# Mixture of experts computed in a second pass over rows routed into per-expert slots

**Trace summary.** How to read it: one execution, slowest core, us unless ns; L and a number is a source line. 1 busy time by engine, 2 the same in 40 slices (tenths; PEclk the granted TensorE clock), 3 DMA queues, 4 the chain that set the end, 5 groups by cost and what they waited for, 6 DMA issues and landing times.

```text
span 1158.4 us, 18065 instructions
## 1 busy us (share of the span) xinstructions
PE 1055.9 (91%) x5670; PEld 780.1 (67%) x5670; DVE 816.6 (70%) x1895; ACT 426.6 (37%) x1282; POOL 272.7 (24%) x293
## 2 busy tenths in 40 slices
PE   6677989989898999989899998989999898998998
PEld 5464767667676766767676675767667686766666
DVE  4476876958677695877869587785958778694732
ACT  1324352524425252342525244252523425252321
POOL 0103131221313123131312313131131313122221
PEclk9887999999999999999999999999999999999999
DMA  9330000000000000000000000000000000000000
GB/s 363 130 127 2 19 1 25 1 17 7 0 23 0 23 0 5 18 0 23 0 23 0 9 13 0 23 0 23 0 5 18 0 23 0 10 0 2 5 5 6
DMA packets 13254, 27.43 MB, mean 24 GB/s; under 512 B 3424, under 2 KB 9760, under 8 KB 12576
## 3 DMA queue, kind: packets, MB, share of 16 engines
q1 hardware_dynamic: 13216, 26.94, 6.6%
HBM read 24.84 MB, written 2.10 MB: 23 GB/s over the span
## 4 chain that ended last, share of the span: by engine, by line
PE 49%; DVE 30%; issue 13%; ACT 6%; DVEq 1%; POOL 1%; DMA 0%; ACTq 0%; SPq 0%; POOLq 0%
DVE q_rotary L1202 10%; PE ps_y L795 9%; DVE conv L1305 8%; PE ps_g L772 7%; PE ps_u L772 6%; PE ps L667 5%; ACT probs L893 3%; PE ps L658 3%; PE ps L728 3%; DVE gu L1373 2%; PE ps L743 2%; PE ps_t L785 2%; PE ps L609 2%; DVE probs L1218 2%; PE ps L633 1%
## 5 line engine op out<-in xcount | busy, mean ns | idle before, releaser
L1052 POOL TENSOR_TENSOR h<-gu,e_w 128x384 f32<-128x384 f32 x128 | 107.3, 839 | 507.6 <-DVE gu L1377 507.6
L772 PE MATMUL ps_g<-w_sb,xnT 128*128 128x384 f32 x480 | 185.4, 510 | 20.2 <-DVE gu L1377 19.2
L795 PE MATMUL ps_y<-w_sb,hT 128*128 128x256 f32 x768 | 191.3, 390 | 0.6 <-ACT hT L979 0.6
L772 PE MATMUL ps_u<-v_sb,xnT 128*128 128x384 f32 x480 | 174.4, 486 | 0.0
L795 PEld LDWEIGHTS ps_y<-w_sb,hT 128*128 128x128 f32 x768 | 143.4, 194 | 25.7 <-ACT hT L979 0.8
L972 ACT ACTIVATE g_th<-ps_g 128x384 f32<-128x384 f32 x120 | 58.2, 485 | 253.1 <-PE ps_u L772 253.1
L1202 DVE TENSOR_TENSOR q_rotary<-ps,c_sb 32x512 f32<-32x512 f32 (+1 forms) x192 | 133.0, 693 | 9.9 <-ACT qT L884 4.5
L772 PEld LDWEIGHTS ps_g<-w_sb,xnT 128*128 128x128 f32 x480 | 86.3, 196 | 76.4 <-DVE gu L1377 35.8
L772 PEld LDWEIGHTS ps_u<-v_sb,xnT 128*128 128x128 f32 x480 | 91.4, 190 | 64.0 <-issue 0.6
L1305 DVE SCALAR_TENSOR_TENSOR conv<-xpad,p_sb,conv 128x128 f32<-128x128 f32 (+1 forms) x288 | 132.6, 527 | 0.0
L1373 DVE SCALAR_TENSOR_TENSOR gu<-g_th,ps_g 128x384 f32<-128x384 f32 x120 | 66.0, 550 | 93.0 <-ACT g_th L972 92.5
(11 more groups left out here) (158 smaller groups left out, 1530.2 us busy)
## 6 DMA issues: line engine op xcount, KB each, us to landing
w_sb<-w SPq DMA_DIRECT2D x2, 3072.0 KB, 17.6
ctx_sb<-ctxT SPq DMA_DIRECT2D x16, 256.0 KB, 2.7
v_sb<-v SPq DMA_DIRECT2D x1, 3072.0 KB, 18.1
x_in<-xt SPq DMA_DIRECT2D x16, 128.0 KB, 2.1
x_res<-xt SPq DMA_DIRECT2D x16, 128.0 KB, 2.0
w_sb<-w_o SPq DMA_DIRECT2D x1, 2048.0 KB, 8.7
out<-x SPq DMA_DIRECT2D x16, 128.0 KB, 1.7
win_sb<-w_in SPq DMA_DIRECT2D x1, 1160.0 KB, 11.1
```

Of the source, the lines that this page charges most:

```text
L772: ins = mm(bank[:, 0:GW], xnT[:, 2, c, :], w[:, c, g * GW:(g + 1) * GW], start=(c == 0), stop=(c == DC - 1))
L795: ins = mm(ps_y[:, 0:D], hT[:, g % 2, c, :], w2_sb[:, g * GC + c, :], start=(g == 0 and c == 0), stop=(g == G - 1 and c == GC - 1))
L1052: gp.tensor_tensor(h[:, g % 2, :].rearrange("p (e f) -> p e f", e=EG), gu[:, g % 2, :].rearrange("p (e f) -> p e f", e=EG), e_w[:, g * EG: ...
```

**Starting point.**

| | before |
|---|---|
| median of 3 runs | 1158.49 us (1156.94 to 1158.8) |
| span of the profiled execution | 1158.4 us |
| busy PE (TensorE matmul) | 1055.9 us, 91% |
| busy PEld (TensorE weight load) | 780.1 us, 67% |
| busy DVE (VectorE) | 816.6 us, 70% |
| busy ACT (ScalarE) | 426.6 us, 37% |
| busy POOL (GpSimd) | 272.7 us, 24% |
| HBM read, written | 24.84 MB, 2.10 MB |
| chain that ended last | PE 49%, DVE 30%, issue 13%, ACT 6% |

**Reference program.**

```python
x = x + _L0_xattn_ref(_layernorm(x), ctx, seg, ...)   # 16 heads, keys within 8 of the row's segment
x = x + _L0_attn_ref(_layernorm(x), ...)              # projections, conv over 4 taps, scan, out-projection
x = x + _L0_ffn_ref(_layernorm(x), ...)

def _moe(x, wg, w1, v1, w2):                          # E=32, K=8, H=256, F=96
    scores = softmax(x @ wg.T)
    weights, idx = top_k(scores, 8); weights = weights / weights.sum(-1)
    h = silu(xs @ w1[e]) * (xs @ v1[e])               # for each row and each of its 8 experts
    return sum over its experts of weight * (h @ w2[e])
```

**Patch.** The main loop keeps attention, scan and, of the experts, the gating; two closing turns shrink accordingly. Per tile, GpSimd writes each row (its 256 values, its 32 expert weights and its row number, 1,160 bytes) to device memory 8 times, by 8 indirect transfers, one for each chosen expert, into that expert's slab; the slot is first_row + how many rows the expert has so far, counted by two small products. The tile's result before the experts goes to sum 0. After the loop a table of 160 blocks is computed on chip (which expert, which first row), the tails of the slabs are filled with rows that go to a spare row, and 160 blocks of 128 rows run, eight to a loop body: loaded from the slots, transposed, gate and up products with the block's expert (chosen by a register), down product, weight applied, and added to one of four sums in device memory by an indirect accumulating transfer. Each sum's next transfer waits for its last. Then the four sums are loaded, added and stored.

```diff
+BLOCKS = 160
...
+UNROLL = 8
+ACCS = 4
...
+ORDER = ["kv", "trm", "lg", "trb", "qc", "kt", "qup0", "bc", "qup1", "xp", "pos", "z", "conv0", "sc0", "sc1", "rc0",
+         "conv1", "conv2", "rc1", "decay", "pt0", "conv3", "cth", "pt1", "xh", "pv", "scan", "ln1", "scanT", "so",
+         "ln3", "wide", "ao", "ln2"]
 
...
+            def keep(t):
+                sp.wait_ge(x2_ready, t + 1)
+                sp.dma_start(sums[0][bass.ts(t, P), :], x2[:]).then_inc(x2_stored, 16)
...
+            sp.wait_ge(tab_ready, 1)
+            sp.wait_ge(sent, T * 8 * 16)
+            for half in range(2):
+                rows = table_values(sp, fill_row, half * E // 2, E // 2, SPARE)
+                for row in rows:
+                    sp.dma_start(slots[bass.ds(row, P), :], x_fill[:]).then_inc(s_tail, 16)
+            sp.wait_ge(s_tail, 16 * (E + 1))
+            sp.wait_ge(tab_ready, 4)
+
+            def rows_of(i):
+                rows = table_values(sp, block_row, i * UNROLL, UNROLL, SPARE)
+                for u in range(UNROLL):
+                    if not (isinstance(i, int) and i == 0):
+                        sp.wait_ge(added[u % ACCS], 16 * (2 * i - 1 + u // ACCS))
+                    sp.dma_start(xg[:, u, :], slots[bass.ds(rows[u], P), :]).then_inc(in_loaded[u], 16)
+
+            blocks(sp, rows_of)
+
+            def pieces(r, k):
+                return sums[r][0:N, :].rearrange("(p k a) d -> p k (a d)", p=P, k=PIECES)[:, k, :]
+
+            for r in range(ACCS):
+                sp.wait_ge(added[r], 16 * (BLOCKS // ACCS))
+            for k in range(PIECES):
+                reuse(sp, s_store, 16 * (k - SLOTS + 1))
+                for r in range(ACCS):
+                    sp.dma_start(part[:, k % SLOTS, r, :], pieces(r, k)).then_inc(in_loaded[k % SLOTS], 16)
+                if k >= SLOTS - 1:
+                    store_piece(k - SLOTS + 1)
+            for k in range(PIECES - SLOTS + 1, PIECES):
+                store_piece(k)
+            sp.wait_ge(s_store, 16 * PIECES)
...
+            def positions(t):
+                pe.wait_ge(gate_step, t * GATE + 3)
+                reuse(pe, counted, t)
+                if isinstance(t, int) and t == 0:
+                    pe.wait_ge(s_pad, 7)
+                mm(ps_y[:, 0:E], const("ones"), so_far[:], start=True, stop=False)
+                mm(ps_y[:, 0:E], const("before"), chosen[:], start=False, stop=True).then_inc(pos_done, 1)
...
+            def xt(i, j, u):
+                pe.wait_ge(in_loaded[u % UNROLL], 16 * (i + 1 + u // UNROLL))
+                if not (isinstance(j, int) and j < 2):
+                    pe.wait_ge(xt_copied, j - 1)
+                for c in range(DC):
+                    ins = nc.tensor.transpose(ps[:, u % 2, c * P:(c + 1) * P], xg[:, u % UNROLL, c * P:(c + 1) * P],
+                                              ident)
+                ins.then_inc(xt_done, 1)
+
+            def gate_up(j, u, e):
+                pe.wait_ge(xt_copied, j + 1)
+                if not (isinstance(j, int) and j < 2):
+                    pe.wait_ge(h_done, j - 1)
+                for c in range(DC):
+                    ins = mm(ps[:, 2 + u % 2, 0:2 * F], xgT[:, u % 2, c, :], wv_sb[:, c, bass.ds(e, 1), :],
+                             start=(c == 0), stop=(c == DC - 1))
+                ins.then_inc(gu_done, 1)
+
+            def h_transpose(j, u):
+                pe.wait_ge(h_done, j + 1)
+                if not (isinstance(j, int) and j < 1):
+                    pe.wait_ge(ht_copied, j)
+                nc.tensor.transpose(ps_t[0:F, 0:P], h[:, u % 2, :], ident).then_inc(ht_done, 1)
+
+            def down(j, u, e):
+                pe.wait_ge(ht_copied, j + 1)
+                if not (isinstance(j, int) and j < 2):
+                    pe.wait_ge(y_copied, j - 1)
+                mm((ps_g, ps_u)[u % 2][:, 0:D], hT[:, u % 2, :], w2_sb[:, bass.ds(e, 1), :], start=True, stop=True)\
+                    .then_inc(y_down, 1)
+
+            def expert_blocks(i):
+                first = isinstance(i, int) and i == 0
+                last = isinstance(i, int) and i > 0
+                j = i * UNROLL
+                e = table_values(pe, block_e, j, UNROLL if last else UNROLL + 2, E - 1)
+                if first:
...
+                    if not (last and u + 3 >= UNROLL):
+                        xt(i, j + u + 3, u + 3)
+                    if not (last and u + 2 >= UNROLL):
+                        gate_up(j + u + 2, u + 2, e[u + 2])
+                    if not (last and u + 1 >= UNROLL):
+                        h_transpose(j + u + 1, u + 1)
+                    down(j + u, u, e[u])
+
+            blocks(pe, expert_blocks)
...
+            def xt(j, u):
+                act.wait_ge(xt_done, j + 1)
+                if not (isinstance(j, int) and j < 2):
+                    act.wait_ge(gu_done, j - 1)
+                fn(xgT[:, u % 2, :, :], ps[:, u % 2, 0:D].rearrange("p (c t) -> p c t", c=DC), ACT.Copy)\
+                    .then_inc(xt_copied, 1)
+
+            def gate_tanh(j, u):
+                act.wait_ge(gu_done, j + 1)
+                if not (isinstance(j, int) and j < 2):
+                    act.wait_ge(gsilu_done, j - 1)
+                fn(g_th[:, u % 2, :], ps[:, 2 + u % 2, 0:F], ACT.Tanh, scale=0.5).then_inc(gth_done, 1)
+
+            def y_copy(i, j, u):
+                act.wait_ge(y_down, j + 1)
+                act.wait_ge(pick_done, j + 1)
+                if not (isinstance(i, int) and i == 0 and u < ACCS):
+                    act.wait_ge(added[u % ACCS], 16 * (2 * i + u // ACCS))
+                fn(y_out[:, u % ACCS, :], (ps_g, ps_u)[u % 2][:, 0:D], ACT.Copy, scale=w_pick[:, u % 4:u % 4 + 1])\
+                    .then_inc(y_copied, 1)
+
...
+            def send(t):
+                reuse(pool, sent, t * 8 * 16)
...
+                gp.tensor_tensor(so_far[:], so_far[:], chosen[:], ALU.add).then_inc(counted, 1)
+                for k in range(8):
+                    gp.indirect_dma_start(out=slots, out_offset=bass.IndirectOffsetOnAxis(ap=row8_u[:, k:k + 1], axis=0),
+                                          in_=x_row[:], in_offset=None).then_inc(sent, 16)
...
+            def add_rows(i):
+                for u in range(UNROLL):
+                    pool.wait_ge(y_copied, i * UNROLL + u + 1)
+                    if not (isinstance(i, int) and i == 0 and u < ACCS):
+                        pool.wait_ge(added[u % ACCS], 16 * (2 * i + u // ACCS))
+                    stand_alone(pool)
+                    r = u % ACCS
+                    gp.indirect_dma_start(out=sums[r],
+                                          out_offset=bass.IndirectOffsetOnAxis(
+                                              ap=xg[:, u, XW:XW + 1].bitcast(U32), axis=0),
+                                          in_=y_out[:, r, :], in_offset=None, compute_op=ALU.add).then_inc(added[r], 16)
+
+            blocks(pool, add_rows)
+            for k in range(PIECES):
+                pool.wait_ge(in_loaded[k % SLOTS], 16 * (BLOCKS // UNROLL + ACCS * (1 + k // SLOTS)))
+                gp.tensor_tensor(part[:, k % SLOTS, 2, :], part[:, k % SLOTS, 2, :], part[:, k % SLOTS, 3, :], ALU.add)\
+                    .then_inc(pair_added, 1)
...
+            def gate(i, j, u):
+                dve.wait_ge(in_loaded[u % UNROLL], 16 * (i + 1 + u // UNROLL))
+                if not (isinstance(j, int) and j < 4):
+                    dve.wait_ge(y_copied, j - 3)
+                v.scalar_tensor_tensor(pick[:], const("expert_no"), block_ef[:, bass.ds(j, 1)],
+                                       xg[:, u % UNROLL, D:XW], ALU.is_equal, ALU.mult,
+                                       accum_out=w_pick[:, u % 4:u % 4 + 1]).then_inc(pick_done, 1)
+                dve.wait_ge(gth_done, j + 1)
+                v.scalar_tensor_tensor(g_th[:, u % 2, :], g_th[:, u % 2, :], 1.0, ps[:, 2 + u % 2, 0:F],
+                                       ALU.add, ALU.mult).then_inc(gsilu_done, 1)
+                dve.wait_ge(gsilu_done, j + 1)
+                if not (isinstance(j, int) and j < 2):
+                    dve.wait_ge(ht_done, j - 1)
+                v.tensor_tensor(h[:, u % 2, :], g_th[:, u % 2, :], ps[:, 2 + u % 2, F:2 * F], ALU.mult)\
+                    .then_inc(h_done, 1)
+
+            def hT_copy(j, u):
+                dve.wait_ge(ht_done, j + 1)
+                if not (isinstance(j, int) and j < 2):
+                    dve.wait_ge(y_down, j - 1)
+                v.tensor_copy(hT[:, u % 2, :], ps_t[0:F, 0:P]).then_inc(ht_copied, 1)
```

More of the change, by code:

```diff
@@ L45 @@
 E, K8, F = 32, 8, 96
[L46 to L49, removed]
+N = T * P
+SLAB = N + P
+SPARE = 1 + E * SLAB
+XW = D + E
+ROW = XW + 2
+BLOCKS = 160
+UNROLL = 8
+ACCS = 4
+ACC_ROWS = N + P
+PIECES, SLOTS = 8, 6
+PW = N // P // PIECES * D
 NEG = -1e30
@@ L56 @@
           ("cos_qT", L), ("sin_qT", L), ("cos_k", R), ("sin_k", R), ("half", 1),
-          ("one", 1)]
```

(148 more changed lines are left out.)

305 lines of the change are left out of this document (148 added, 157 removed), and 3 rows, old and new, of the table ORDER.

**Predicted.** The prediction took TensorE to bound the old loop, and VectorE and the attention's hand-overs the new one. First pass 878 (63 + 780 + 35) + 15 + 352 + 30 = 1275 us; it predicted 1270, range 1160 to 1400.

**Effect.** Run time went up by 33.9%.

The changed kernel took 1551.5 us (median of 4 runs, 1547.27 to 1553.57) where the kernel before took 1158.45 us: a ratio of 1.3395, 95% interval 1.3364 to 1.3427, so 34% slower. Its profiled execution spans 1545.4 us.

The account below looks back on a forecast made before the run.

Parts of the forecast that it names:

- the first turn: First pass up to the first turn's end: 63 us, read from the old kernel.
- 15 turns of the loop: New main loop, attention and scan with gating but no dense expert products: 52 us a turn, 15 x 52 = 780.
- last tile's scan, gating and sends: End of the first pass: some 35 us for the last tile's scan and gating.
- table and tail fills: After the loop: counting, block table and tail fills, small dependent steps with a transfer of about 2 us: 15 us.
- 160 blocks: Second pass, overlapping nothing: 2.2 us for each block of 128 rows, 352 us in all.
- adding the sums, storing: Kernel's end: adding four sums of 2.1 MB and storing the result moves 10.5 MB, about 30 us.
- The prediction's reason: Loop without experts: VectorE and the attention's hand-overs bound a turn, so it won't shrink with TensorE's work; 52 us expected.
- TensorE's part: In each block: three transposes at 284 ns and products at 284, 340 (two) and 390 ns, 1.9 us.
- The allowance of 0.3 us for loop edges and waits: In each block: loop edges, register loads and waits on accumulating transfers take 1.9 us to 2.2 us.
- The strongest case for a faster kernel: Whole kernel: better overlap, 46 us a turn, blocks at 1.75 us, 788 + 12 + 280 + 25 = 1105 us; faster 0.16.

**Why the prediction was wrong.**

The direction was right (slower), the size was not: 1270 us, with a range of 1160 to 1400, against 1551.5 us.

**Main cause of the measured outcome.** The dense expert work was largely hidden beside the rest of the loop, and the second pass is hidden beside nothing. With the dense expert work alone taken out of the old kernel, and no second pass, TensorE's busy time in a turn fell from 60.3 to 41.3 us, but the turn only from 67.1 to 57.9 us, and the kernel took 979.08 us where the old one took 1161.26: 182 us is all there was to win in this loop. The changed kernel won 83.5 us by the last attention result, and after its last send it spends 494.6 us (1050.8 to 1545.4) on tables, blocks and sums, with no attention or scan left to overlap. With its sends, tail fills and blocks left out it took 1077.05 us, so these alone cost 474 us. Set beside the old kernel without dense expert work, whose span is 181.1 us shorter than the old one's, the account closes: 53.4 us more up to the last attention result, 20.1 more from the last attention result to the last send (65.0 us against the 44.9 that the other kernel needs to its end), and the 494.6; 568.1 - 181.1 = 387 us, the difference of the spans.

The prediction had this mechanism. Its sum of 1275 us came out 270 us short of the trace's 1545.4, and each term that followed the first turn was set too low:

| term | predicted, us | measured, us |
|---|---|---|
| 15 turns of the loop | 15 x 52 = 780 | 15 x 61.5 = 922.6 |
| last tile's scan, gating and sends | 35 | 65.0 |
| table and tail fills | 15 | 38.2 |
| 160 blocks | 352 | 416.5 |
| adding the sums, storing | 30 | 39.9 |

**The step that failed: a turn of the new loop at 52 us, gating included.** This term missed by 143 us, over half of the error, and put right it alone moves the sum from 1275 to 1418 us, past the upper end of the range. The second turn of the old kernel, attention and scan without gating, had been read off the trace at 54.6 us, and the forecast went below it for no measured reason. The old loop with only its dense expert work left out takes 57.9 us a turn, gating included. The new loop takes 61.4 us with neither sends nor blocks, and 61.5 with them. So 2.6 us of the miss are the guess below the row, 3.3 us what a steady turn with gating, the last addition and the store has above that second turn, 3.5 us the rest of the new loop (gating in two parts, the counting of slots, the row for sending, and their waits, not told apart), and 0.1 us the sends.

The prediction's reason, that VectorE and the attention's hand-overs bound the loop once the experts are gone, fits these runs but isn't proved by them. VectorE is busy 42.17 us of 61.44, close to its 40.23 us in the old kernel's second turn. The chain of waits from 493 to 555 us has some 26 us of VectorE's instructions, 12 us of TensorE's, and 20 us for which the profile shows no cause.

**The last tile's scan and gating, put at 35 us, missed by 30 us.** From the last attention result to the last send VectorE is busy 25.5 us of 65, TensorE 24.9, GpSimd 24.2: hardly anything overlaps, and the granted clock is 0.58. The last eight sends take 10 us of it, at the very end. The old loop without dense expert work, at a clock of 0.65, takes 44.9 us from there to its end, so 35 us was too little even without sends.

**The table and tail fills, put at 15 us, missed by 23 us.** They were priced as a chain of small steps with one transfer. SyncE's queue took 22.2 us for the 32 tail fills: 0.51 us for each, one after another, and 6.0 us in their middle to read the second half of their rows from a table. Reading the first half came before, and the last fill landed 4.2 us after its issue.

**A block, put at 2.2 us, missed by 0.4 us, 64 us in all, and by the wrong parts.** TensorE's part was put at 1.9 us by adding mean durations. But instructions overlap: undisturbed blocks follow at 1.5 us at the full clock, and at 2.82 and 2.36 us in the two blocks behind each gap in TensorE's work, where the granted clock is 0.54. The allowance of 0.3 us for loop edges and waits was the part too small. In the group of eight blocks from 1237.56 to 1258.42 us, 20.9 us long, the gap at the loop edge takes 4.0 us, the slow blocks behind it about 2.2 more than two fast ones, and waits for input loads 1.7. Letting input loads go without waiting for the sums to land brought the rhythm from 2.54 to 2.31 us, and reading the table of experts once instead of in each loop body brought it on to 1.86, where GpSimd's transfers set the pace. So table reads at the loop edge, with the slow clock behind them, cost at least 0.45 us a block and the round trip 0.23 us. Making the transfers plain writes, by itself, gave 0.20 us, for the same round trip.

**The final sums, put at 30 us, missed by 10 us.** The 10.5 MB are as forecast (263 GB/s over 39.9 us); it was the rate that was set too high.

**The strongest case for a faster kernel was never near.** It took turns of 46 us from a new order of attention and scan. Their steps stand in the same order in both kernels, and the old loop without any dense expert work takes 57.9 us a turn. Its other term, blocks at 1.75 us, wasn't reached either: the best variant had 1.86.

What stays open: how much of the loop the lower clock costs. The new loop ran at 0.75 where the old one ran at 1.00. Unread gate and up products as filler raised the clock to 0.97, and the turn became longer, 60.6 us against 57.9, so the filler's own cost hides the clock's. An estimate: the 12 us of TensorE's matmuls in a turn's chain would be some 2 us shorter if all went from 355 ns back to the 284 ns that a product of 128 columns took in the old kernel.

**What to carry to other kernels.**

Before moving work out of an overlapped loop, measure or read the loop without it: the time it gives back, not the busy time that it removes, is what the new stage may cost. Here 182 us stood against 495 us of serial work, and the fastest variant with a second pass, which reads the table of experts only once and so gives the blocks wrong experts, still took 1438.48 us. And price a loop over many small blocks by its edges: table reads on the sequencer that feeds the busiest engine come once per body, and a buffer held until a transfer has landed adds waits for its round trip (0.45 and 0.23 us a block here, of 2.54).

**What the runs showed of the hardware.**

- An indirect transfer of 128 rows of 1 KB from GpSimd held that engine for 1.56 us when it adds in device memory and 0.96 us when it writes; it landed after 3.9 us and 2.4 us.
- Eight indirect sends in the middle of a turn, 7.8 us of GpSimd's time, cost the loop 0.1 us of 61.5: with them left out a turn took 61.4 us.
- Ten values read from a table into TensorE's registers were 2.7 us of instructions on its sequencer (a load of 0.88 to 1.32 us, then 0.16 us a value), and with the pauses between them filled a gap of 4 us between its matmuls.
- Transfers that SyncE issues with a row number from a register followed each other at 0.51 us (32 tail fills of 145 KB).
- TensorE's granted clock in the blocks was 0.89 with that gap and 1.00 without it. In the two blocks behind one such gap it was 0.54, and four gate and up products took 1.49 us; afterwards it was 1.00 and they took 0.81 us.
- In the attention and scan loop the granted clock was 0.74 without dense expert work and 0.97 with unread products as filler, and the turn with filler was the longer one (60.6 us against 57.9).
